# Relative attention with two sets of PSUM banks for the distances, and the residual addition moved from VectorE to ScalarE and GpSimd

## What was changed

The four banks of a tile's distances now alternate between two sets (the four banks of the scores, and the four that held probabilities and mixed results), and the projections, the values and the turned rows of a group use banks of the sets too. TensorE waits for the copies of the tile before the last one, rather than of the last. The first four loads of distances are issued behind two more stores. In the loop, VectorE no longer adds a tile's result to X: ScalarE copies it to a new tile `res`, first thing of an iteration, and GpSimd adds that to X after making the keys of a tile five further on. Statistics are taken one iteration later.

```diff
+        boe, res = sb("boe", [P, D]), sb("res", [P, 2, D])
...
-        psZ = [K.psS[i // 2][:, (i % 2) * 512:(i % 2) * 512 + 4 * SPAN] for i in range(4)]
+        sets = bank_views(K)[4:8], bank_views(K)[0:4]
+        own = lambda g: sets[g % 2]
+        psZ = lambda t, i: sets[(t // GT + t + 1) % 2][i][:, 0:4 * SPAN]
+        psRows = lambda g: own(g - 1)[1] if g else sets[1][1]
...
                 for t in range(TILES):
                     store(t)
-                    if 2 <= t < AHEAD + 2:
-                        load(t - 2)
+                    if 4 <= t < AHEAD + 4:
+                        load(t - 4)
...
+                def add_result(t):
+                    if not 0 <= t < TILES:
+                        return
+                    pool.wait_ge(s["resout"], t + 1)
+                    if t == 0:
+                        pool.wait_ge(s["bias"], 1)
+                    pool.tensor_tensor(K.X[:, t, :], K.X[:, t, :], res[:, t % 2, :], ALU.add).then_inc(s["xsum"], 1)
+
                 for t in range(2, TILES):
                     keys(t)
-                    if t in (9, 13):
-                        twice_scale(pool, K, n6, mvn, rsn, (t - 9) // 4)
-                twice_scale(pool, K, n6, mvn, rsn, 2)
+                    add_result(t - 5)
+                    if t in (10, 14):
+                        twice_scale(pool, K, n6, mvn, rsn, (t - 10) // 4)
+                for t in range(TILES - 5, TILES):
+                    add_result(t)
+                    if t == TILES - 3:
+                        twice_scale(pool, K, n6, mvn, rsn, 2)
...
                 def turn_rows(g):
 
                     pe.wait_ge(m["normed"], g + 1)
-                    wait(pe, s["kout"], g)
+                    if g == 1:
+                        pe.wait_ge(s["biasout"], 1)
                     for i in range(GT):
-                        last = pe.transpose(K.psM[:, i * P:(i + 1) * P], xn[:, g % 2, i, :], K.ident)
+                        last = pe.transpose(psRows(g)[:, i * P:(i + 1) * P], xn[:, g % 2, i, :], K.ident)
...
                 def group(g):
                     cols = slice(g * GT * P, (g + 1) * GT * P)
                     pe.wait_ge(m["copied"], g + 1)
-                    wait(pe, s["qout"], g)
-                    pe.matmul(K.psO[:, :], w("WqT"), K.XnT[:, cols], start=True, stop=True).then_inc(s["q"], 1)
-                    pe.matmul(K.psM[:, :], w("WkT"), K.XnT[:, cols], start=True, stop=True).then_inc(s["k"], 1)
-                    wait(pe, s["vout"], g - 1)
-                    if g == 1:
-                        pe.wait_ge(s["biasout"], 1)
+                    for i in (2, 3, 0, 1):
+                        wait(pe, s[f"zo{i}"], GT * g - 1)
+                    pe.matmul(own(g)[2], w("WqT"), K.XnT[:, cols], start=True, stop=True).then_inc(s["q"], 1)
+                    pe.matmul(own(g)[3], w("WkT"), K.XnT[:, cols], start=True, stop=True).then_inc(s["k"], 1)
...
                 def distances(t):
 
-                    pe.wait_ge(s["qout"], t // GT + 1)
+                    g = t // GT
+                    pe.wait_ge(s["qout"], g + 1)
+                    if t % GT == 1:
+                        pe.wait_ge(s["kout"], g + 1)
+                        pe.wait_ge(s["vout"], g + 1)
+                        pe.wait_ge(m["copied"], min(g + 2, GROUPS))
                     for i in range(4):
                         rows = slice(32 * i, 32 * i + 32)
-                        wait(pe, s[f"zo{i}"], t)
+                        wait(pe, s[f"zo{i}"], t - 1 if t % GT else t)
...
                     pe.wait_ge(s["normed"], t + 1)
-                    wait(pe, s["xsum"], t)
+                    wait(pe, s["resout"], t)
                     pe.transpose(K.psM[:, 0:P], o[:, t % 2, :], K.ident).then_inc(s["oT"], 1)
...
-                for t in range(TILES + 2):
+                def result(t):
+                    if not 0 <= t < TILES:
+                        return
+                    act.wait_ge(s["wo"], t + 1)
+                    wait(act, s["xsum"], t - 1)
+                    act.copy(res[:, t % 2, :], K.psM[:, P:P + D]).then_inc(s["resout"], 1)
+
+                for t in range(TILES + 3):
+                    result(t - 3)
                     tcopy(t - 1)
                     exp(t)
                     outT(t - 2)
...
-                def finish(t):
-                    if not 0 <= t < TILES:
-                        return
-                    dve.wait_ge(s["wo"], t + 1)
-                    dve.wait_ge(s["bias"], 1)
-                    dve.tensor_tensor(K.X[:, t, :], K.psM[:, P:P + D], K.X[:, t, :], ALU.add).then_inc(s["xsum"], 1)
-
                 for t in range(TILES + 3):
                     shift(t)
                     normalise(t - 2)
-                    finish(t - 3)
-                    if t in (7, 11, 15):
-                        dve.wait_ge(s["xsum"], t - 3)
-                        group_stats(dve, n6, st6n, mvn, K.X, (t - 7) // 4)
+                    if t in (8, 12, 16):
+                        dve.wait_ge(s["xsum"], t - 4)
+                        group_stats(dve, n6, st6n, mvn, K.X, (t - 8) // 4)
                     if t in (13, 16, 18):
                         group_norm(dve, n6, K.xn6, mvn, rsn[:, 0, :], K.X, (13, 16, 18).index(t))
```

More of the change, by code:

```diff
@@ L2130, in stage_relative @@
                               "st0 st1 st2 st3 st4 st5 st6 st7 in0 in1 in2 in3 kin scored biased maxed shifted exped "
-                              "turned tcopied mixed recip normed oT oTc wo xsum added")
+                              "turned tcopied mixed recip normed oT oTc wo resout xsum added")
         sb = lambda n, sh, dt=F32: st.enter_context(nc.sbuf_tensor("u5_" + n, sh, dt))
@@ L2141, in stage_relative @@
         rl, o, oT = sb("rl", [P, PAIRS, 2]), sb("o", [P, 2, D]), sb("oT", [D, P])
-        bvb, boe = sb("bvb", [D, P]), sb("boe", [P, D])
+        bvb, boe, res = sb("bvb", [D, P]), sb("boe", [P, D]), sb("res", [P, 2, D])
         m, mv, rstd = K.n5
@@ L2239, in group @@
                                 lo = (g * GT + i) * P + 64 * b
-                                last = pe.matmul(psV[g % 2][64 * hh:64 * hh + 64, i * P + 64 * b:i * P + 64 * b + 64],
+                                last = pe.matmul(own(g)[0][64 * hh:64 * hh + 64, i * P + 64 * b:i * P + 64 * b + 64],
                                                  K.XnT[:, lo:lo + 64], wv[:, :, hh, :], start=True, stop=True)
@@ L2245, in distances @@
                 def distances(t):
-                    pe.wait_ge(s["qout"], t // GT + 1)
+                    g = t // GT
[4 more added lines that the diff above has]
+                        pe.wait_ge(m["copied"], min(g + 2, GROUPS))
                     for i in range(4):
                         rows = slice(32 * i, 32 * i + 32)
-                        wait(pe, s[f"zo{i}"], t)
+                        wait(pe, s[f"zo{i}"], t - 1 if t % GT else t)
                         for c in range(4):
                             lo = 32 - 32 * (c % 2)
-                            last = pe.matmul(psZ[i][32 * c:32 * c + 32, :], QT[rows, t * P + 32 * c:t * P + 32 * c + 32],
+                            last = pe.matmul(psZ(t, i)[32 * c:32 * c + 32, :], QT[rows, t * P + 32 * c:t * P + 32 * c + 32],
                                              relz[rows, lo:lo + SPAN, :].rearrange("p j h -> p (j h)"), start=True, stop=True)
@@ L2339, in zcopy @@
                     wait(act, s[f"st{t % SLOTS5}"], 16 * (t // SLOTS5))
-                    act.copy(Z[:, t % SLOTS5, i, :, :], psZ[i].rearrange("p (j h) -> p j h", h=4)).then_inc(
+                    act.copy(Z[:, t % SLOTS5, i, :, :], psZ(t, i).rearrange("p (j h) -> p j h", h=4)).then_inc(
                         s[f"zo{i}"], 1)
@@ L2349, in rows_out @@
                     act.wait_ge(m["turned"], g + 1)
-                    act.copy(K.XnT[:, g * GT * P:(g + 1) * GT * P], K.psM[:, :]).then_inc(m["copied"], 1)
+                    act.copy(K.XnT[:, g * GT * P:(g + 1) * GT * P], psRows(g)).then_inc(m["copied"], 1)
                 rows_out(0)
@@ L2355, in _ @@
                     act.wait_ge(s["q"], g + 1)
-                    act.activation(QT[:, cols], K.psO[:, :], ACT.Identity, bias=w("bq1")).then_inc(s["qout"], 1)
+                    act.activation(QT[:, cols], own(g)[2], ACT.Identity, bias=w("bq1")).then_inc(s["qout"], 1)
                     act.wait_ge(s["k"], g + 1)
-                    act.activation(KT[:, cols], K.psM[:, :], ACT.Identity, bias=w("bk1")).then_inc(s["kout"], 1)
+                    act.activation(KT[:, cols], own(g)[3], ACT.Identity, bias=w("bk1")).then_inc(s["kout"], 1)
                     rows_out(g + 1)
@@ L2397, in zcopy @@
                     wait(dve, s[f"st{t % SLOTS5}"], 16 * (t // SLOTS5))
-                    dve.tensor_copy(Z[:, t % SLOTS5, i, :, :], psZ[i].rearrange("p (j h) -> p j h", h=4)).then_inc(
+                    dve.tensor_copy(Z[:, t % SLOTS5, i, :, :], psZ(t, i).rearrange("p (j h) -> p j h", h=4)).then_inc(
```

(2 more changed lines are left out.)

## The program it belongs to

```python
def _L1_attn_ref(x, Wq, bq, Wk, bk, Wv, bv, Wo, bo, rel_emb):
    ...
    q = split_heads(lin(x, Wq, bq))
    k = split_heads(lin(x, Wk, bk))
    v = split_heads(lin(x, Wv, bv))
    r = jnp.arange(L)
    idx = r[None, :] - r[:, None] + (MAX_LEN - 1)
    rel = rel_emb[idx]
    qk = jnp.einsum('bhld,bhrd->bhlr', q, k) / np.sqrt(HEAD_DIM)
    qk = qk + jnp.einsum('bhld,lrd->bhlr', q, rel)
    att = jax.nn.softmax(qk, axis=-1)
    out = jnp.einsum('bhlr,bhrd->bhld', att, v)
    out = out.transpose(0, 2, 1, 3).reshape(B, L, D_MODEL)
    return lin(out, Wo, bo)

    ...
    x = x + _L1_attn_ref(_layernorm(x, axis=-1), L1_attn_Wq, L1_attn_bq, L1_attn_Wk, L1_attn_bk, L1_attn_Wv, L1_attn_bv, L1_attn_Wo, L1_attn_bo, L1_attn_rel_emb)
    x = x + _L1_ffn_ref(_layernorm(x, axis=-1), L1_ffn_ln1_weight, L1_ffn_ln1_bias, L1_ffn_ln2_weight, L1_ffn_ln2_bias, L1_ffn_qkv_weight, L1_ffn_proj_weight, L1_ffn_router_weight, L1_ffn_moe_w1, L1_ffn_moe_w2)
```

## Where the time went without the edit

| | |
|---|---|
| median of three runs | 1022.01 us (1021.97 to 1023.32) |
| the profiled execution, its own time | 1022.61 us |
| its span in the trace | 1020.8 us |
| TensorE matmuls, busy | 922.8 us, 90% of the span |
| VectorE, busy | 646.3 us, 63% |
| ScalarE, busy | 520.9 us, 51% |
| GpSimd, busy | 441.1 us, 43% |
| stage, span time | about 686 to 806 us |
| stores of distances | 16 of 768.0 KB, 7.3 us to landing |
| loads of distances | 64 of 128.0 KB, 2.9 us to landing |

### Profiler output for the unedited kernel

How to read it: one execution, slowest core, us unless ns; L and a number is a source line. 1 busy time by engine, 2 the same in 40 slices (tenths; PEclk the granted TensorE clock), 3 DMA queues, 4 the chain that set the end, 5 groups by cost and what they waited for, 6 DMA issues and landing times. The chain is left out here.

```text
span 1020.8 us, 32045 instructions
## 1 busy us (share of the span) xinstructions
PE 922.8 (90%) x13475; PEld 692.4 (68%) x13475; DVE 646.3 (63%) x1320; ACT 520.9 (51%) x1069; POOL 441.1 (43%) x455
## 2 busy tenths in 40 slices
PE   7999999999778878999999999979899688898993
PEld 6888888888556657888888656644355445567773
DVE  6555655556536648676778899965699566722334
ACT  3655555455445435666666666644465447441221
POOL 2222232333232535766777535423245365165343
PEclk9999999999999778999999999998999799799997
DMA  9300070000000010000000000006943000112336
GB/s 286 156 1 1 1 209 1 2 1 2 1 0 2 1 42 2 4 3 3 3 3 4 3 4 4 4 3 220 391 136 85 21 25 4 43 48 72 101 93 188
DMA packets 46941, 55.37 MB, mean 54 GB/s; under 512 B 4464, under 2 KB 38768, under 8 KB 46416
## 3 DMA queue, kind: packets, MB, share of 16 engines
q1 hardware_dynamic: 44816, 49.07, 15.4%
q0 software_dynamic: 1984, 4.26, 1.2%
HBM read 30.13 MB, written 23.19 MB: 52 GB/s over the span
## 5 line engine op out<-in xcount | busy, mean ns | idle before, releaser
L583 POOL TENSOR_TENSOR c_P<-c_P,c_rl 128x1024 f32<-128x1024 f32 x32 | 60.7, 1896 | 180.4 <-DVE c_rl L810 180.4
L1836 ACT COPY e_PT<-probsT 128x512 f32<-128x512 f32 x128 | 69.0, 591 | 68.5 <-PE probsT L1669 68.5
L807 DVE TENSOR_REDUCE c_rl<-c_P 128x8 f32<-128x1024 f32 x32 | 39.0, 1220 | 76.7 <-ACT c_P L364 76.6
L660 PEld LDWEIGHTS mixed<-XnT,c_AQ 128*128 128x128 f32 x512 | 64.3, 192 | 32.3 <-issue 31.9
L1845 ACT ACTIVATE e_P<-e_P 128x512 f32<-128x512 f32 x128 | 74.4, 637 | 4.8 <-DVE e_P L1992 3.6
L695 PE MATMUL mixed<-c_PT,ctx 128*128 128x512 f32 x128 | 68.0, 613 | 4.9 <-ACT c_RT L770 3.1
L660 PE MATMUL mixed<-XnT,c_AQ 128*128 128x128 f32 x512 | 69.7, 280 | 0.0
L770 ACT COPY c_RT<-mixed 128x512 f32<-128x512 f32 x64 | 37.5, 586 | 62.0 <-PE mixed L695 62.0
L1669 PE MATMUL probsT<-W,e_P 128*128 128x128 f32 x512 | 68.3, 277 | 0.0
L680 PE MATMUL scores<-ctxT,c_GT 128*128 128x128 f32 x512 | 63.6, 277 | 0.8 <-ACT XnT L481 0.8
L1947 DVE TENSOR_REDUCE e_mx<-scores 128x16 f32<-128x1024 f32 x32 | 39.2, 1224 | 38.1 <-PE scores L1655 38.1
(11 more groups left out here) (413 smaller groups left out, 2269.2 us busy)
## 6 DMA issues: line engine op xcount, KB each, us to landing
hbm_dist<-u_Z SPq DMA_DIRECT2D x16, 768.0 KB, 7.3
u_S<-hbm_dist SPq DMA_DIRECT2D x64, 128.0 KB, 2.9
hbm_results<-c_blank SPq DMA_DIRECT2D x1, 3072.0 KB, 14.2
e_w<-in_w SPq DMA_DIRECT2D x12, 256.0 KB, 2.8
r_shared<-hbm_results SPq DMA_DIRECT2D x12, 256.0 KB, 4.6
W<-in_wpack SPq DMA_DIRECT2D x1, 2489.0 KB, 12.6
hbm_slots<-c_blank SPq DMA_DIRECT2D x6, 350.0 KB, 6.2
e_xin<-hbm_slots SPq DMA_DIRECT2D x6, 350.0 KB, 3.7
```

Of the source, the lines that this page charges most:

```text
L583: pool.tensor_tensor(pr, pr, bc(rl[:, a.up, :].unsqueeze(2), [P, PAIRS, KEYS]), ALU.mult).then_inc(s["scaled"], 1)
L660: last = pe.matmul(bank[:, (h % 4) * P:(h % 4 + 1) * P], AQ[:, h, :], K.XnT[:, a.t * P:(a.t + 1) * P], start=True, stop=True)
L807: dve.tensor_reduce(rl[:, a.up, :], at.P[:, a.up, :].rearrange("p (g k) -> p g k", g=PAIRS), AX.X, ALU.add).then_inc(s["chain"], 1)
L1836: act.copy(PT[:, n % 2, half * 512:(half + 1) * 512], K.psT[:, half * 512:(half + 1) * 512]).then_inc(s["tcopied"], 1)
```

## Forecast, written ahead of the run

The prediction took the hand-over of one bank set between TensorE and the copying engines to bound the distances; -7.0 + 1.0 - 1.0 + 0.5 = -6.5 us gave 1015.5 us, range 1012.5 to 1019.5 us.

## On the chip

About level: a run takes 0.38% less time than it did.

The changed kernel takes 1017.52 us, the median of 20 runs, against 1021.99 us of the kernel before in 20 runs beside them. The ratio is 0.9962 with a 95% interval of 0.9948 to 0.9977: 3.9 us faster, between 2.4 and 5.3 us (the two medians lie 4.5 us apart).

The account below looks back on a forecast made before the run.

Parts of the forecast that it names:

- The hand-over of the banks: In the distances, two bank sets let matmuls run under copies: 1.75 us less in each of four groups, 7.0 us.
- 705.96 + 3 x 1.02: In the distances, the next group's projections need only three tiles of copies, so start about 709.1 instead of 710.87 us.
- the first score waits for every copy: Between distances and softmax, the first score needs all copies, so the whole 7.0 us gain is serial.
- The queue takes back 1 us: In the DMA queue, full at 421 GB/s, later loads are needed some 7 us earlier; 1 us is taken off.
- eight slots and four loaded tiles: In the distances' buffering, these should hide most of the loads being needed some 7 us earlier.
- Steady tiles gain little: In the softmax loop, VectorE loses a 0.28 us addition per tile, but TensorE's scores end at nearly the same moment.
- late tiles about 1 us together: In the softmax loop, tiles VectorE makes late, behind statistics and normalisations, give back about 0.2 us each, some 1 us together.
- The tail, 0.5 us longer: At the stage's end, ScalarE's copy and GpSimd's addition lengthen the tail by about 0.5 us.
- The strongest way to the other side: Queue holds back all 7 us, ScalarE's copy adds 0.25 us in 13 tiles: near 1025.3 us; slower had chance 0.05.

## Looking back

### Why the prediction was right in its direction and too large

The main cause of the measured outcome: with two bank sets the copies of the distances no longer wait for TensorE's refill, so the first score starts 7.3 us sooner (36.79 us after the stage's start instead of 44.11). But the DMA queue, full with the stores and loads of the distances, delivers the fifth tile's data when it did before, 55.3 us after the stage's start and 55.0 before the change, and so 3.5 us are taken back before the sixth score. The stage gains 4.2 us between the two traces, the kernel 3.9 us (2.4 to 5.3) in the times. The distances' half of the change alone gives practically all of it: without the loop's half the ratio was 0.9966, with it 0.9962.

- **The hand-over of the banks, 4 x 1.75 = 7.0 us.** Right in mechanism and size. From the first copy to the first score the time fell by 6.75 us, by 1.75, 1.79 and 1.79 us in the first three groups and 1.42 in the last. The other 0.57 us of the 7.3 lie ahead of the first copy, where TensorE's clock rose sooner in this trace; no run shows that the change does this. Two steps were less sure than they read: 705.96 + 3 x 1.02 is 709.0 and not 709.1, which makes 1.85 us a group by its own rows, and that the first score waits for every copy stands in none of them. The traces bear it out: TensorE sat idle until the last copies for 0.88 us before the change and for 1.21 us after.
- **The queue takes back 1 us.** This is the term that was mis-sized: it takes 3.5 us. The prediction trusted that eight slots and four loaded tiles hide most of a need that comes 7 us earlier. The slots did, with one copy waiting 0.17 us for a store; the loaded tiles didn't. Only the first four tiles are loaded between the stores; the loads of the fifth were issued behind the sixteenth store, at 728 to 732 us, into a queue that ran at 412 to 442 GB/s, and landed 8.2 to 9.3 us later. The prediction didn't ask when the fifth tile is needed: its score starts 15.1 us after the first in the kernel before, so at 51.9 us after the stage's start with a first score at 36.8, but its load let it start only at 55.35. The queue decides this and not the banks: in five traces the load's landing stayed at 54.4 to 55.3 us after the stage's start, with one set of banks or two, with the loop's half of the change or without it, and with TensorE's clock up or down. With only half of the bytes stored, it came at 44.7 us, the sixth score came 19.00 us after the first, as before the change, and the kernel took 1013.5 us, ratio 0.9915 (0.9884 to 0.9947).
- **Steady tiles gain little, late tiles about 1 us together.** Right that TensorE and VectorE meet in the loop: after the change VectorE is idle for 0.28 us exactly where the addition of 0.28 us stood, until the scores end. The late tiles gave 0.3 us, not 1. The loop's half of the change alone took 1022.0 us, ratio 1.000 (0.998 to 1.002).
- **The tail, 0.5 us longer.** It isn't: from the last score to the next stage 14.96 us, against 15.10 before, and 14.82 with the loop's half alone. Why isn't shown; in the traces the last group statistics now come behind the scaling of the last tile but one, where they came ahead of it.
- **The strongest way to the other side**, the queue holding back the whole 7 us and ScalarE's copy ahead of the turned probabilities costing 0.25 us in 13 tiles, didn't happen. The queue held back half. From the sixth to the last score it took 41.6 us with the copy, 41.9 without.

The sum of the prediction, -6.5 us, asks for 2.3 us more than the traces' -4.2 give: the queue's term was 2.5 us too small and the loop's 0.7 too large, less 0.3 that the first score and 0.6 that the tail gave beyond their terms. So the direction rests on a mechanism that was right; that 1017.5 us lies inside the range rests on the range's width, since the prediction didn't foresee the fifth tile's wait.

One more suspect was there. In the profiled run of the changed kernel TensorE's granted clock fell to 0.50, its lower level, behind a wait of 1.93 us for the first exponentials, and a score's matmuls took 1.54 us instead of 1.02. The Trainium skill, "TensorE: Matmul & The Clock Gate", section "HAM oscillation — how this bites in real kernels", tells of a kernel whose TensorE waits for a transfer in every step and goes on at the lower clock; this trace agrees in part, as here the matmuls first went on at the upper clock (0.97 in 728 to 730 us, then 0.50), and in the kernel before the same wait of 1.93 us was followed by no fall. But here the fall cost nothing, since the load behind it landed later anyway: in a trace without a fall ahead of it the fifth score started 55.44 us after the stage's start, in the one with the fall at 55.35, and matmuls added to keep TensorE at work held the clock up and left the time at 1017.3 us.

Placing the loads elsewhere moves the limit on by a tile rather than lifting it. With a fifth loaded tile, whose loads go between the stores, no score waits for a load, but the kernel took 1017.0 us: the fall of the clock was no longer hidden, and TensorE stood still for 1.5 us in the middle of a tile. With the clock held up as well, the sixth score came 20.0 us after the first, against 22.5 in the changed kernel and 19.0 before, and the sixth tile's data had landed only 0.2 us ahead of it. The time was 1016.5 us, ratio 0.9947 (0.9921 to 0.9973), not told apart from the changed kernel by its times. That the bytes are the limit, and not the place of the loads alone, is argued from these landings and from the kernel with half of the stores; a kernel with fewer bytes and the loads held at their old place wasn't run.

### What to carry to other kernels

When a change makes a producer faster whose output goes through a full queue, find the first consumer that isn't supplied ahead, and work out when it will want its data and when the queue can deliver: that difference comes off the producer's gain, here 3.5 of 7.3 us. A second set of banks is worth about its copies' idle time, here the 0.5 us between two tiles' copies, 6.75 us over sixteen tiles. An operation that sits in another engine's waiting time can be moved away without any gain; look whether the next instruction starts by its own engine or by a releaser at the same moment.

### What the runs showed of the hardware

In the changed kernel the queue carried 409 to 442 GB/s from 724 to 736 us of the span, while it mostly stored rows of 6 KB, but only some 250 GB/s when only the loads of 1 KB pieces were left, at a DMA share of 1.1; so the loads weigh more on the queue than their bytes. The Trainium skill, "DMA: Bandwidth & Descriptors", section "Why small descriptors are slow (HBM only)", puts a fixed overhead of about 3 cycles on each packet, whose bytes move in beats of 32: for 1 KB that would be 3 cycles of 35, an estimate of 9% from that page. The trace shows some 40% between the two kinds of transfer, so by the measurement more than that is at work; these loads also read from memory, at starts that step by a skewed row, where the stores write to it.

Behind the last eight stores, each of the four DMA instructions that load the fifth tile took 1.13 to 1.21 us of the issuing queue's time in the changed kernel, against a median of 0.43 us over all loads.

TensorE stopped in the middle of a tile's 64 mixing matmuls, released by nothing that the profile shows, for 1.49 us with five loaded tiles, 0.55 us with the added matmuls, 0.82 and 0.43 us with both, and 0.26 us with the distances alone. It didn't in the changed kernel's own trace, in the kernel before, with the loop alone or with half of the stores. So a full queue isn't enough to make these stops, and what does stays open. The times hint at a link between the queue and the spread: five runs with half of the stores lay between 1013.0 and 1014.2 us, while the changed kernel's twenty lay between 1015.2 and 1022.2. Five runs are few, and the link wasn't tested by itself.
